# The sum of residual and second FFN bias moved from GpSimd to VectorE, with a new order of work on all engines

### Which function is being tuned?

```python
for l in range(LAYERS):
    Y = _msr(_layernorm(X, ln1_w[l], ln1_b[l]), WQ[l], WK[l], WV[l], WG[l], WO[l], gn_w[l], gn_b[l], D) + X
    Hn = _layernorm(Y, ln2_w[l], ln2_b[l])
    X = jax.nn.gelu(Hn @ ffn_w1[l] + ffn_b1[l], approximate=False) @ ffn_w2[l] + ffn_b2[l] + Y
...
h = _L0_tok_ref(x, ...)
h = h + _L0_attn_ref(_layernorm(h, axis=-1), ...)
h = h + _L0_ffn_ref(_layernorm(h, axis=-1), ...)
```

### What does the change do?

The addition that makes `Y1b` moves from GpSimd's `feed` to VectorE's, where it stands in the list behind the second norm's multiplication. GpSimd's semaphore wait for it goes with it; its signal `y1b_s` and its reader stay. Beside that the nominal times of nearly all parts on all four engines change a little, and so the order in which the streams interleave. No arithmetic is added or left out.

```diff
-HLAG = 12.18
+HLAG = 12.28
...
 # gpsimd
             def embed(it, s, h):
-                yield 44.48
+                yield 44.74
                 side_norm_rstd(it, s, 0, h)
-                yield 52.47
+                yield 51.8
...
             def attend(it, s, l, h):
-                yield -2.74
+                yield -2.45
...
-                yield 16.96
+                yield 16.97
...
             def feed(it, s, l, h):
                 k = it * LAYERS + l
-                yield -2.95
+                yield -2.89
                 norm_rstd(it, s, 2 * l, h)
-                yield 4.41
-
-                pool.wait_ge(y1_s[s], nth(k, 2, h))
-                pool.tensor_tensor(Y1b[s][:, CS[h], :], Y1[s][:, CS[h], 0:WIDE],
-                                   param("ffn_b2", l, WIDE).unsqueeze(1).to_broadcast([P, 2, WIDE]), ALU.add)\
-                    .then_inc(y1b_s[s], 1)
...
 # scalar
             def attend(it, s, l, h):
...
-                yield 13.23
+                yield 14.63
                 act.wait_ge(y_p[s], nth(k, 2, h))
...
-                yield 21.47
+                yield 20.85
                 act.wait_ge(yT_p[s], nth(k, 2, h))
...
             def feed(it, s, l, h):
-                    yield (5.06, 5.16)[m]
+                    yield (4.81, 5.55)[m]
                     act.wait_ge(f_p[s], nth(k, 4, 2 * h + m))
...
-                yield 9.97
+                yield 9.49
...
 # vector
             def attend(it, s, l, h):
-                yield -2.66
+                yield -2.52
...
-                yield 5.24
+                yield 4.43
                 dve.wait_ge(tg_s[s], nth(k, 2, h))
...
-                    yield (11.38, 12.26)[m]
+                    yield (11.54, 12.11)[m]
...
-                yield 22.65
+                yield 21.98
                 dve.wait_ge(z_a[s], nth(k, 2, h))
...
             def feed(it, s, l, h):
-                yield -1.13
+                yield -0.95
                 dve.wait_ge(n_rstd[s][h], nth(it, OWN, 2 * l))
                 norm_apply(s, h, Y1, rstd)
-                yield 7.7
+                yield 4.32
+                dve.tensor_tensor(Y1b[s][:, cs, :], Y1[s][:, cs, 0:WIDE],
+                                  param("ffn_b2", l, WIDE).unsqueeze(1).to_broadcast([P, 2, WIDE]), ALU.add)\
+                   .then_inc(y1b_s[s], 1)
+                yield 8.13
                 dve.wait_ge(ff_p[s], nth(k, 2, h))
                 dve.wait_ge(y1b_s[s], nth(k, 2, h))
...
             def route(it, s, h):
-                yield 1.01
+                yield 1.41
...
-                yield 7.33
+                yield 9.34
...
 # tensor
             def attend(it, s, l, h):
-                yield 0.13
+                yield -0.03
                 norm_T(it, s, 2 * l, h, a)
-                yield 3.05
+                yield 2.89
...
-                yield 13.05
+                yield 13.54
                 pe.wait_ge(kv_s[s], nth(k, 2, h))
...
-                yield 20.53
+                yield 20.81
                 pe.wait_ge(y_n[s], nth(k, 2, h))
...
             def feed(it, s, l, h):
-                yield 0.7
+                yield 1.07
                 norm_T(it, s, 2 * l + 1, h, b)
-                yield 3.63
+                yield 3.66
...
-                        yield (6.36, 7.86)[f // 2]
+                        yield (6.37, 8.66)[f // 2]
                         pe.wait_ge(f_s[s], nth(k, 4, 2 * h + f // 2))
```

More of the change, by code:

```diff
@@ L600, in feed @@
                 k = it * LAYERS + l
-                yield -2.95
+                yield -2.89
                 norm_rstd(it, s, 2 * l, h)
-                yield 4.41
-                pool.wait_ge(y1_s[s], nth(k, 2, h))
-                pool.tensor_tensor(Y1b[s][:, CS[h], :], Y1[s][:, CS[h], 0:WIDE],
-                                   param("ffn_b2", l, WIDE).unsqueeze(1).to_broadcast([P, 2, WIDE]), ALU.add)\
-                    .then_inc(y1b_s[s], 1)
             def route(it, s, h):
-                yield 3.45
+                yield 2.33
                 side_norm_rstd(it, s, 1, h)
-                yield 69.81
+                yield 70.7
                 pool.wait_ge(r_slot[s], nth(it, 2, h))
@@ L645, in embed @@
             def embed(it, s, h):
-                yield 25.58
+                yield 23.28
                 act.wait_ge(accT_p[s], nth(it, 2, h))
                 act.activation(side_T[s][:, TS[h]], bank_b(s, h)[:, 0:2 * P], ACT.Copy).then_inc(accT_s[s], 1)
-                yield 41.73
+                yield 41.25
                 act.wait_ge(h0_p[s], nth(it, 2, h))
                 act.activation(h0[s][it % 2][:, CS[h], :], chunks(bank_b(s, h))[:, 0:2, :], ACT.Copy).then_inc(h0_s[s], 1)
-                yield 48.66
+                yield 48.23
                 act.wait_ge(x0_s[s], nth(it, 2, h))
@@ L669, in attend @@
                 k = it * LAYERS + l
-                yield 0.5
+                yield 0.83
                 norm_T(it, s, 2 * l, h, bank_a(s, h), param("ln1_w", l), param("ln1_b", l))
-                yield 4.5
+                yield 4.3
                 act.wait_ge(g_p[s], nth(k, 2, h))
@@ L675, in attend @@
                 act.activation(tg[s][:, TS[h]], bank_a(s, h)[:, 2 * P:], ACT.Tanh, scale=0.5).then_inc(tg_s[s], 1)
-                yield 8.73
+                yield 8.35
                 act.wait_ge(qkT_p[s], nth(k, 2, h))
@@ L690, in attend @@
                                bias=param("gn_b", l), scale=param("gn_w", l)).then_inc(z_a[s], 1)
-                yield 25.19
+                yield 25.39
                 act.wait_ge(y1_s[s], nth(k, 2, h))
@@ L696, in feed @@
                 k = it * LAYERS + l
-                yield 1.18
+                yield 1.2
                 norm_T(it, s, 2 * l + 1, h, bank_b(s, h), param("ln2_w", l), param("ln2_b", l))
                 for m in range(2):
-                    yield (5.06, 5.16)[m]
+                    yield (4.81, 5.55)[m]
                     act.wait_ge(f_p[s], nth(k, 4, 2 * h + m))
@@ L712, in route @@
             def route(it, s, h):
-                yield 19.16
+                yield 19.1
                 act.wait_ge(rT_p[s], nth(it, 2, h))
@@ L870, in embed @@
             def embed(it, s, h):
-                yield 0.39
+                yield 0.16
                 dve.wait_ge(x_in[s], (it + 1) * 16)
@@ L880, in embed @@
                     if g in (2, 4):
-                        yield (1.44, 7.37)[g // 2 - 1]
+                        yield (1.53, 7.53)[g // 2 - 1]
                     for i, c in enumerate(half_chunks(h)):
@@ L891, in embed @@
                         last.then_inc(acc_step[s][h], 1)
-                yield 41.74
+                yield 42.12
                 dve.wait_ge(h0_s[s], nth(it, 2, h))
                 side_norm_moments(it, s, 0, h, h0[s][it % 2])
-                yield 45.95
+                yield 45.45
                 side_norm_apply(it, s, 0, h, h0[s][it % 2], X0[s][:, :, 1:WIDE]).then_inc(x0_s[s], 1)
@@ L908, in attend @@
                     norm_apply(s, h, X, rstd)
-                yield 4.81
+                yield 4.42
                 dve.wait_ge(qk_p[s], nth(k, 2, h))
@@ L921, in attend @@
                    .then_inc(sw_s[s], 1)
-                yield 8.95
+                yield 8.94
                 own = (2, 1)[h]
@@ L939, in attend @@
                 n = CH * HEADS // 2
-                yield 14.88
+                yield 14.7
                 dve.wait_ge(y_sq[s], nth(k, 2, h))
@@ L943, in attend @@
                                   axis=AX_X, op=ALU.add).then_inc(y_ms[s], 1)
-                yield 18.66
+                yield 18.54
                 dve.wait_ge(y_r[s], nth(k, 2, h))
@@ L949, in attend @@
                    .then_inc(y_n[s], 1)
-                yield 22.65
+                yield 21.98
                 dve.wait_ge(z_a[s], nth(k, 2, h))
                 dve.tensor_tensor(zp[s][:, ts], zp[s][:, ts], sw[s][:, ts], ALU.mult).then_inc(z_s[s], 1)
-                yield 24.88
+                yield 25.03
                 dve.wait_ge(o_p[s], nth(k, 2, h))
@@ L990, in each @@
                     return a.unsqueeze(2).to_broadcast([P, 2, E])
-                yield 44.97
+                yield 44.1
                 dve.wait_ge(r_lg[s], nth(it, 2, h))
@@ L1003, in route @@
                    .then_inc(r_pk[s], 1)
-                yield 57.38
+                yield 57.52
                 dve.wait_ge(r_pos[s], nth(it, 2, h))
@@ L1122, in embed @@
             def embed(it, s, h):
-                yield 22.35
+                yield 22.71
                 pe.wait_ge(acc_step[s][h], (it + 1) * (2 * NG))
@@ L1127, in embed @@
                 half_transposes(bank_b(s, h), side_n[s], h).then_inc(accT_p[s], 1)
-                yield 41.5
+                yield 41.37
                 pe.wait_ge(accT_s[s], nth(it, 2, h))
@@ L1155, in attend @@
                 mm(a[:, 2 * P:], lw[:, l, LW["g"]], xT[s][:, TS[h]]).then_inc(g_p[s], 1)
-                yield 7.08
+                yield 7.27
```

(12 more changed lines are left out.)

### Where does the old version spend its time?

How to read it: one execution, slowest core, us unless ns; L and a number is a source line. 1 busy time by engine, 2 the same in 40 slices (tenths; PEclk the granted TensorE clock), 3 DMA queues, 4 the chain that set the end, 5 groups by cost and what they waited for, 6 DMA issues and landing times.

```text
span 2774.4 us, 49151 instructions
## 1 busy us (share of the span) xinstructions
PE 2503.3 (90%) x16336; PEld 2118.3 (76%) x16336; DVE 2042.3 (74%) x6264; ACT 1556.8 (56%) x4733; POOL 1981.5 (71%) x2286
## 2 busy tenths in 40 slices
PE   0489999999999999999999999999999999967775
PEld 0378888888888888888888888888888888855553
DVE  5368887888787878787878788877878787764443
ACT  0256666666666666656666666666656666632322
POOL 4787777777777787868787778777777754434665
PEclk9799999999999999999999999999999999988887
DMA  4521121202121212112111112020211100004543
GB/s 161 200 71 58 61 63 31 91 25 99 25 97 27 97 26 93 30 60 62 61 61 62 61 59 65 25 97 25 97 27 33 29 16 1 9 9 132 146 129 95
DMA packets 107320, 181.25 MB, mean 65 GB/s; under 512 B 23748, under 2 KB 46406, under 8 KB 106960
## 3 DMA queue, kind: packets, MB, share of 16 engines
q1 hardware_dynamic: 73296, 110.87, 11.9%
q0 software_dynamic: 33792, 67.45, 8.9%
HBM read 89.54 MB, written 90.78 MB: 65 GB/s over the span
## 4 chain that ended last, share of the span: by engine, by line
PE 69%; POOL 12%; DVE 7%; issue 5%; another core or an unknown queue 2%; ACT 1%; DMA 1%; SPq 1%; DVEq 0%; POOLq 0%; ACTq 0%
PE psum L1093 62%; POOL grams L558 6%; PE psum L1112 4%; PE psum L1161 3%; POOL gr L597 2%; DMA grams<-expert_w 1%; DVE hid L937 1%; POOL side_rstd L576 1%; POOL routed_rows L617 1%; POOL rstd L569 1%; PE psum L1107 1%; DVE side_n L866 1%; DVE xn L852 1%; ACT sq L685 0%
## 5 line engine op out<-in xcount | busy, mean ns | idle before, releaser
L558 POOL DMA_INDIRECT grams<-gram_table,idx_all x768 | 778.0, 1013 | 194.5 <-issue 185.5
L1093 PE MATMUL psum<-xT,lw 128*128 128x256 f32 x1920 | 485.7, 384 | 11.9 <-ACT xT L666 8.5
L569 POOL TENSOR_TENSOR rstd<-ss,con 128x2 f32<-128x2 f32 x320 | 231.4, 723 | 253.0 <-ACT squares L659 229.1
L1093 PE MATMUL psum<-lw,hid 128*128 128x129 f32 x3072 | 409.7, 276 | 1.7 <-ACT hid L704 1.7
L1093 PE MATMUL psum<-qm,qkT 128*128 128x512 f32 x768 | 372.0, 607 | 25.5 <-issue 17.3
L1093 PEld LDWEIGHTS psum<-lw,hid 128*128 128x128 f32 x3072 | 381.6, 192 | 9.0 <-ACT hid L704 3.6
L1093 PE MATMUL psum<-V,hid 128*128 128x32 f32 x3072 | 383.1, 269 | 4.4 <-issue 2.0
L1093 PEld LDWEIGHTS psum<-V,hid 128*128 128x128 f32 x3072 | 375.4, 193 | 11.3 <-issue 10.7
L1093 PEld LDWEIGHTS psum<-xT,lw 128*128 128x128 f32 x1920 | 338.2, 192 | 50.2 <-ACT xT L666 13.0
L704 ACT ACTIVATE hid<-psum,par 128x256 f32<-128x256 f32 x768 | 317.9, 474 | 49.5 <-PE psum L1093 44.2
L597 POOL TENSOR_TENSOR gr<-ms,con 128x8 f32<-128x8 f32 x192 | 324.7, 1691 | 16.0
(11 more groups left out here) (179 smaller groups left out, 4833.4 us busy)
## 6 DMA issues: line engine op xcount, KB each, us to landing
routed_rows<-pad SPq DMA_DIRECT2D x265, 264.0 KB
grams<-expert_w SPq DMA_DIRECT2D x44, 321.0 KB
grams<-gram_table,idx_all POOLq DMA_INDIRECT x768
grams<-routed_rows SPq DMA_DIRECT2D x44, 264.0 KB
xb<-x SPq DMA_DIRECT2D x32, 256.0 KB
lw<-layer_w SPq DMA_DIRECT2D x1, 2503.5 KB, 12.0
routed_rows<-row,slot POOLq DMA_INDIRECT x128
con<-consts SPq DMA_DIRECT2D x1, 1339.5 KB, 6.0
```

What stands on the lines that cost most here:

```text
L558: pool.indirect_dma_start(grams[s][:, g, c, :], None, gram_table, bass.IndirectOffsetOnAxis(ap=idx_all[:, g, at:at + 1], axis=0))\
L569: pool.tensor_tensor(rstd[s][:, CS[h]], ss[s][:, CS[h]], const("half")[:, 0:2], ALU.pow)\
L1093: return pe.matmul(dst, lhsT, rhs, start=start, stop=stop)
```

### How fast was the old version?

| | value |
|---|---|
| median of 3 runs | 2771.86 us (2767.47 to 2773.38) |
| the profiled execution, its own time | 2776.29 us |
| its span in the trace | 2774.4 us |
| busy PE | 2503.3 us, 90% |
| busy PE weight load | 2118.3 us, 76% |
| busy DVE | 2042.3 us, 74% |
| busy POOL | 1981.5 us, 71% |
| busy ACT | 1556.8 us, 56% |
| mean granted clock of PE | 0.972 |

### What was expected?

The prediction took TensorE to bound the steady part, with the expert loop untouched. The move counted as nearly nil and the new order as a 9 us gain: 2772 - 9 = 2763 us, range 2738 to 2790.

### Faster or slower?

Change in run time: +1.8%.

The kernel after takes 2820.53 us (2818.01 to 2823.22) against 2771.81 us (2767.47 to 2776.16) for the kernel before: ratio 1.0175, 95% interval 1.0164 to 1.0186. It is 49 us slower. The prediction was 2763 us, faster.

What follows compares the result with a forecast made beforehand.

Steps and rivals of the forecast that it cites:

- TensorE sets the time, and the change can move only its idle part, 54 us: Steady part: TensorE busy 291.87 of 300 us; only its idle 8.1 us, 54 us over 2,000, can move.
- The move is nearly nil, plus or minus 4 us: TensorE's waits: sooner roots from GpSimd offset by later masked scores from VectorE; some 4 us over the steady part.
- the 82 us counted: VectorE's added work: 192 additions of 0.426 us, 10 us in each 300, leaving it below TensorE.
- Loosened positions let producers finish first; credit the new order with 9 us: TensorE's list: later positions let producers finish before TensorE arrives, gaining a sixth of 54 us, 9 us.
- The two numbers that it named, 8.66 and 13.54: New TensorE positions: second FFN product at 8.66 in place of 7.86, value product at 13.54 in place of 13.05.
- The way to the other side: VectorE answers later at masked scores and norms; TensorE's waits double, 15 us more, 2787 us; slower by over 0.2%: 0.29.

### Why was the prediction wrong?

**Main cause.** The new order of the instruction lists costs the time. The move of the addition saves time in the old order and none in the new one. With the move alone and every list otherwise as before, the kernel took 0.9884 (0.9866 to 0.9901) of the time before; with the new nominal times alone and the addition still on GpSimd, 1.0163 (1.0146 to 1.0180); with both, 1.0175 (1.0164 to 1.0186). Added one at a time to the move, VectorE's new times cost 3.2 points (1.0201), GpSimd's 2.1 (1.0097), ScalarE's 1.6 (1.0040) and the new lag between the halves 0.6 (0.9948). These sum to 7.5 points while all together cost 2.9, so they don't add; TensorE's list was not tried alone. On the kernel after, VectorE's old times gave back 1.0 point (1.0074) and ScalarE's old times nothing (1.0181); GpSimd's were not put back. In both trials VectorE's list is the largest of those tried. Its 3.2 points are no measure of its part in the change, though: about half is TensorE's clock. In that run TensorE was busy for 46.0 us longer with the same matmuls, of 90.4 us between the traces, at a mean clock of 0.98 from 300 to 2400 us; in the kernel after the mean is 1.00.

**"TensorE sets the time, and the change can move only its idle part, 54 us": right about the place, wrong as a bound.** TensorE's idle time was 8.13 us in the 300 us from 1200 before and 12.44 after. The number was read as the most that can be won, but a list in a bad order can lose more than what is left to win. From the first to the last layer output it took 2332.5 us before and 2377.8 us after, which is more than the 40.2 us between the two traces.

**"The move is nearly nil, plus or minus 4 us": mis-sized, and right in the new order by luck.** Alone it saved 1.16%, 2793.76 - 2760.03 = 34 us in one session; with the new order it saved nothing (1.0175 with it, 1.0163 without). The term counted busy time and one wait of TensorE, and left out VectorE's 46.3 us of waiting for GpSimd's roots between 600 and 1800 us; with the addition gone from GpSimd's list that wait was 30.0 us, and TensorE's idle time in that stretch was 1200 - 1177.13 = 22.9 us in place of 1200 - 1170.13 = 29.9. That these 7 us make the gain is argued from two traces of different sessions, and they are less than all of it (an estimate of 12 us over the 2,000 steady ones). The estimate of the addition's length on VectorE, 426 ns, was good (420 ns). But VectorE's busy time did not rise by the 82 us counted: it went from 2042.3 to 2059.7 us with the move alone. Other groups got shorter at the same time (the 128x128 sums of the n-gram rows 360 to 344 ns, for one), and why stays open.

**"Loosened positions let producers finish first; credit the new order with 9 us": the step that failed.** It had the wrong sign. The order lost 1.6 points with the addition on GpSimd and 2.9, some 80 us, on top of the move. The prediction judged the new numbers on TensorE one by one. But a nominal time acts only where it passes another stream's. The two numbers that it named, 8.66 and 13.54, pass none: with these two alone in the kernel before, the build rule makes the same lists as before. In the whole change the order of attention and FFN parts on TensorE stays the same from start to end; the swaps sit on the other three engines and in TensorE's router and embedding parts. So none of the layers' positions on TensorE was loosened, and what changed was when the other engines answer. Two places were visible. On VectorE, with its new times added to the move, the router's choice ran between the two masked scores, and TensorE stood for 1.28 us in place of 0.44; the new lag takes this place away again, so it is no part of the change's 49 us. On GpSimd, in the kernel after, a root that had to wait 4.83 us for its square sums stood ahead of the router's scatter, which had filled that gap before, so that the next root came behind the scatter. The Trainium skill, in "PSUM — Partial Sum Buffer", section "Engine vs sequencer instructions", says that the queues of ScalarE, VectorE and GpSimd are strictly first in, first out. The trace agrees: both scatters of the kernel after start 0.2 and 0.3 us behind the instruction ahead of them and none passes the waiting root.

**The way to the other side, "a fuller VectorE answers late, TensorE's waits behind it double, 2787 us": right about the direction of the waits, wrong about their size and reason.** TensorE's waits behind VectorE's norms and masked scores grew from 8.9 us to 18.4 + 9.9 + 7.6 = 35.9 us between 600 and 1800 us, to four times and not to twice. But VectorE was busy for 236.40 of 300 us, less than before; with the move alone it was fuller, 986.37 of 1200 us, and TensorE waited less. What made it late, by the rows, was GpSimd, for whose group norm roots it waited 67.5 us in place of 46.3, and the places in its own list.

**What fell on the way.** TensorE's longest steady wait in the kernel after, 2.06 us once per pair of sequences, ends behind a root that stands behind another root which nothing needs yet. With that swap alone, beside the move, the kernel took 0.9886, the same as without it: the swap is free. The late root stood at the end of 20 us in which GpSimd had no gap, and a late start of that stretch is the likely reason. Which single places of the new order carry how much stays open.

### What carries over to other kernels?

When a change of placement comes with a new order of work, judge and time them apart: here the move alone gave 1.2%, the order alone cost 1.6%, and together they cost 1.75%. With one list per engine, look for two things in each list: an instruction that will wait standing ahead of one that is ready, and side work standing inside a tight chain; and write the two orders next to each other before counting any busy time, as numbers that cross no neighbour do nothing. A wait at the end of a filled queue is read back to where the engine last stood idle; the swap just ahead of it was free here. And split a longer time into TensorE idle and TensorE busy: where the busy time of the same matmuls grew, as by 46 of 90 us here, look at the granted clock before counting waits.

### What did the hardware show that was not expected?

The move from GpSimd to VectorE made the same addition shorter (697 to 420 ns) and, in the old order of work, the kernel faster. The Trainium skill's page "Perfetto Trace Analysis" advises in "Optimizing GPSIMD Operations" to prefer other engines where possible, and the move alone agrees with 0.9884. It also says, in "Optimizing Scalar/DVE Operations", that moving work between GpSimd and VectorE might not help, as they share an SBUF read port. Here it helped in the old order (0.9884) and not in the new one (1.0175 against 1.0163), and no run shows whether the port had a part in either.

TensorE's granted clock can fall in a busy steady part, and it falls right behind a short wait. Three stretches: the move alone, the move with VectorE's new times, and 5 us inside the second (the clock is the third value from the end, the first after the length is TensorE's busy time):

```profile
300.00:2400.00 2100.00, 2061.84 (x13900) 1776.91 (x13900) 1719.95 (x5397) 1328.97 (x4160) 1446.97 (x1677) 1.00 0.17 53
```

```profile
300.00:2400.00 2100.00, 2023.85 (x13310) 1740.49 (x13310) 1653.89 (x5192) 1275.46 (x3997) 1433.46 (x1636) 0.98 0.17 53
...
655.00:660.00 5.00, 5.00 (x21) 4.55 (x20) 2.00 (x4) 1.23 (x3) 2.24 (x4) 0.50 0.05 13
```

A clock of 0.50 is the lower of the two levels, 1.2 GHz. TensorE had stood for 1.28 us until 653.19 us and was busy without a gap from 655 to 660. A matmul took 2061.84 / 13900 = 148 ns on average in the first and 2023.85 / 13310 = 152 ns in the second.

How often it happens differs. With VectorE's new times the clock was below 1.00 in the 5 us behind 14 of the 28 waits of 1.28 us between 300 and 2400 us, with GpSimd's new times behind 11 of the 13 waits of 2.0 us, and in the kernel after behind only 3 of the 13 waits of 2.05 us. With the move alone no wait was longer than 0.94 us, and no stretch of 5 us was below 1.00. So the length of the wait does not decide it alone, and what else does is not shown. The mean over 300 to 2400 us rounds to 1.00 in the kernels before and after. By an estimate from stretches of 5 us, the lower level took about 5 us from the kernel after and 2 us from the kernel before, so little of the 49 us is clock; in the run with VectorE's new times it took about 49 us.
